# Attention's PSUM banks: three for scores and two for the other units, in place of two and three

## What was changed

One of the eight banks moves from the units (G) to the scores (S). The score matmul and the mask operation go round three banks, the units go round two, and the two waits that guard the banks follow.

```diff
-        S = banks[0:2]
-        T = banks[2:4]
-        C = banks[4]
-        G = banks[5:8]
+        S = banks[0:3]
+        T = banks[3:5]
+        C = banks[5]
+        G = banks[6:8]
...
         def bank(par, name):
-            return G[ORDER.index(name) % 3]
+            return G[ORDER.index(name) % 2]
...
                 if piece == 0 and not (isinstance(b, int) and b == -1 and ORDER.index(name) < 2):
-                    pe.wait_ge(g_free, unit(b, name) - 2)
+                    pe.wait_ge(g_free, unit(b, name) - 1)
...
-                            if not isinstance(b, int) or b > 0 or p >= 2:
-                                pe.wait_ge(s_done, n - 1)
-                            pe.matmul(S[p % 2][:, :], stack[0:SR, hd, 0, P * tq:P * tq + P], stack[0:SR, hd, 1, :],
+                            if n >= 3:
+                                pe.wait_ge(s_done, n - 2)
+                            pe.matmul(S[n % 3][:, :], stack[0:SR, hd, 0, P * tq:P * tq + P], stack[0:SR, hd, 1, :],
                                       start=True, stop=True).then_inc(s_full, 1)
...
-                            dve.tensor_tensor_reduce(pf[r][:, :], S[p % 2][:, :], bias_q[1 - par][:, tq, :], -SCALE,
+                            dve.tensor_tensor_reduce(pf[r][:, :], S[n % 3][:, :], bias_q[1 - par][:, tq, :], -SCALE,
```

## The program it belongs to

```python
def _L0_gnn_ref(x, adj, Wq, Wk, Wv, Wg, bg):        # NH = 8 heads of DK = 32
    q = (x @ Wq.T).reshape(b, n, NH, DK)
    k = (x @ Wk.T).reshape(b, n, NH, DK)
    v = (x @ Wv.T).reshape(b, n, NH, DK)
    scores = jnp.einsum('bqhd,bkhd->bhqk', q, k) / jnp.sqrt(jnp.float32(DK))
    scores = jnp.where((adj != 0)[:, None, :, :], scores, -jnp.inf)
    attn = jax.nn.softmax(scores, axis=-1)
    c = jnp.einsum('bhqk,bkhd->bqhd', attn, v).reshape(b, n, h)
    gate = jax.nn.sigmoid(jnp.concatenate([c, x], axis=2) @ Wg.T + bg)
    return gate * x + (1.0 - gate) * c

x = x + _L0_gnn_ref(_layernorm(x), adj, ...)
x = x + _L0_ffn_ref(_layernorm(x), ...)
```

## Baseline

| | |
|---|---|
| time, median of 3 runs | 2016.8 us (2015.73 to 2018.67) |
| profiled execution, its own time | 2023.47 us |
| its span in the profile | 2021.8 us |
| TensorE busy (matmul) | 1850.0 us, 92% |
| VectorE busy | 1340.7 us, 66% |
| ScalarE busy | 1120.9 us, 55% |
| GpSimd busy | 980.8 us, 49% |
| granted clock, mean | 0.975 |
| first and last score matmul start | 40.2 and 962.4 us |
| score matmuls | 512, median 479 ns |

### Profiler output for the unedited kernel

One profiled execution on the slowest core, in us unless ns is written; L12 is line 12 of the kernel. 1 busy time (PEld: TensorE's weight loads), 2 busy tenths in 40 slices (PEclk: granted clock), 3 DMA queues, 4 the chain that ended last, 5 costly groups with the idle time before them and its releaser, 6 DMA issues. The chain is left out here.

```text
span 2021.8 us, 36393 instructions
## 1 busy us (share of the span) xinstructions
PE 1850.0 (92%) x12793; PEld 1543.5 (76%) x12793; DVE 1340.7 (66%) x3002; ACT 1120.9 (55%) x2503; POOL 980.8 (49%) x648
## 2 busy tenths in 40 slices
PE   3899999999999999999579999999999999999996
PEld 2677777777777777777458888888888888888885
DVE  2577667667776776776364444567777777777772
ACT  2887778777777777787133333334444334434442
POOL 1134343334434433443344000368777787777774
PEclk8999999999999999999779999999999999999998
DMA  4434555444455544543245222355555555555552
GB/s 122 110 107 141 168 155 153 133 146 133 134 153 158 154 135 141 142 135 102 74 161 174 95 94 94 134 170 153 132 137 154 157 156 141 140 139 157 157 126 32
DMA packets 143347, 272.92 MB, mean 135 GB/s; under 512 B 15680, under 2 KB 94656, under 8 KB 138176
## 3 DMA queue, kind: packets, MB, share of 16 engines
q1 hardware_dynamic: 113024, 228.84, 36.7%
q0 software_dynamic: 30144, 41.77, 10.3%
HBM read 143.85 MB, written 76.36 MB: 109 GB/s over the span
## 5 line engine op out<-in xcount | busy, mean ns | idle before, releaser
L748 DVE CUSTOM_DVE_ANT_0 pf<-bank,bias_q 128x512 f32<-128x512 f32 x512 | 350.7, 687 | 271.4 <-PE bank L425 261.6
L1025 POOL TENSOR_TENSOR wl<-raw,wh 128x1024 fp32r<-128x1024 f32 x120 | 309.3, 2769 | 327.5 <-DVE wh L1290 327.5
L1316 DVE TENSOR_TENSOR al<-am,ah 128x512 fp32r<-128x512 f32 x220 | 324.6, 1475 | 153.7 <-ACT ah L1258 153.7
L552 ACT ACTIVATE pf<-pf,nmax 128x512 f32<-128x512 f32 x512 | 373.8, 730 | 45.2 <-DVE nmax L748 43.5
L1258 ACT ACTIVATE ah<-am 128x512 fp32r<-128x512 f32 x220 | 139.1, 632 | 399.4 <-DVE am L1314 399.4
L1168 PE MATMUL fbank<-xh,wh 128*128 128x512 f32 x880 | 348.0, 396 | 12.4 <-DVE xl L1305 12.4
L1169 PE MATMUL fbank<-xl,wh 128*128 128x512 f32 x880 | 347.9, 395 | 0.0
L1170 PE MATMUL fbank<-xh,wl 128*128 128x512 f32 x880 | 347.8, 395 | 0.0
L435 PE MATMUL bank<-ident,pf 128*128 128x128 f32 x2048 | 315.3, 277 | 18.2 <-ACT pt L540 18.0
L540 ACT ACTIVATE pt<-bank 128x512 f32<-128x512 f32 x512 | 307.6, 601 | 14.2 <-PE bank L435 13.7
L435 PEld LDWEIGHTS bank<-ident,pf 128*128 128x128 f32 x2048 | 256.6, 142 | 74.4 <-issue 23.5
(11 more groups left out here) (177 smaller groups left out, 3339.1 us busy)
## 6 DMA issues: line engine op xcount, KB each, us to landing
raw<-in_w_all SPq DMA_DIRECT2D x39, 1536.0 KB, 8.4
stack<-qk SPq DMA_DIRECT2D x384, 128.0 KB, 2.3
xb<-xg_dram SPq DMA_DIRECT2D x39, 520.0 KB, 4.4
adj_i<-in_adj SPq DMA_DIRECT2D x32, 512.0 KB, 5.2
xn<-in_x SPq DMA_DIRECT2D x16, 512.0 KB, 5.3
xn_dram<-xn SPq DMA_DIRECT2D x16, 512.0 KB, 3.0
xp<-in_x SPq DMA_DIRECT2D x16, 512.0 KB, 6.4
xnp<-xn_dram SPq DMA_DIRECT2D x16, 512.0 KB, 7.7
```

Source lines behind the costliest of these rows:

```text
L552: act.activation(pf[i][:, :], pf[i][:, :], ACT.Exp, bias=nmax[:, i:i + 1], scale=-1.0, accum_out=den[:, g, tq, j:j + 1]).then_inc(p_exp, 1)
L748: dve.tensor_tensor_reduce(pf[r][:, :], S[p % 2][:, :], bias_q[1 - par][:, tq, :], -SCALE, -3.0 * MASKED, ALU.add, ALU.min, nmax[:, r:r + ...
L1025: pool.tensor_tensor(wl[s][:, c], raw[s][:, c], f32(wh[s][:, c]), ALU.subtract).then_inc(s_wl, 1)
L1316: dve.tensor_tensor(al[s][:, m, :], am[m % 2][:, :], f32(ah[s][:, m, :]), ALU.subtract).then_inc(s_al, 1)
```

## Measured

The kernel now needs 3.0% more time.

The changed kernel takes 2078.2 us (median of 8 runs, 2074.89 to 2081.31) against 2016.47 us (8 runs) for the kernel before: a ratio of 1.0304, 95% interval 1.029 to 1.0317. It is 62 us slower, twice the 30 us that were predicted.

What follows compares the result with a forecast made beforehand. TensorE was taken to bound attention. R0's 14 x 2.2 = 31 us, under 1 us for batch 1 and an allowance of 2 us gave 2016.8 + 30 = 2047; the forecast was 2046 us, range 2032 to 2054.

Steps and rivals of the forecast that it cites:

- the 30 us that were predicted: Whole kernel: the summed loss in attention, added to 2016.8 us to give 2047 us; slower was given 0.90.
- That the third score bank gives the changed kernel nothing: Attention scores: waits of 1.5 us per batch go, but TensorE then stands at R0, as VectorE gets nothing earlier.
- That TensorE stands at C1 and R0 until VectorE has emptied their banks: Attention: C1 waits for V1's copy (521.2 us), R0 for C0's low half (523.6), 2.2 us later than before.
- 31 for R0: Attention: R0 runs in full in 14 of the 16 batches, each 2.2 us later, 31 us.
- under 1 for batch 1: Batch 1 of attention, C1 without R0: 2.1 us later, 1.5 back, under 1 us lost.
- That no later wait takes the shift in: Batch behind R0: next score matmul and Z0 shift by the same 2.2 us; no later wait seems long enough.
- 2 us for that and for a slightly better granted clock: Whole kernel: an allowance of 2 us for later waits taking in some shift and for a slightly better clock.
- The strongest way to the other side: Attention: VectorE's queue moves forward, C0 and V1 are freed in time, 22 us gained, about 1995 us; faster 0.05.

## Review

### Why the change cost twice what was predicted

**What caused the loss.** In each batch TensorE comes to the second half of the V projection (V1), the two transposes of the attention output (C0, C1), the router's sums (R0) and the first piece of the gate (Z0), in this order; "C0 to Z0" is the time from the start of the one to the start of the other. The kernel became 62 us slower (2016.5 to 2078.2) because the units lost their third bank, and not through anything at the scores: with the banks left as they were and only the stricter wait put in, so that each unit waits for the emptying of the unit two before it, the kernel took 2075.4 us against 2023.0, a ratio of 1.027. TensorE then has to wait, in each batch, for VectorE to empty V1 ahead of C1 and C0 ahead of R0. Half of the loss is this waiting, 2.3 us a batch. The other half is TensorE's clock: at the end of the 2.76 us that TensorE waits ahead of C1, or just behind, it falls to 1.2 GHz in each of batches 1 to 14, for 6.8 us, which costs another 2.0 us a batch.

**That the third score bank gives the changed kernel nothing, as VectorE sets the time there: right.** The prediction held that the waits at the score matmuls would go, and that TensorE would only come sooner to R0. They went from 25.8 to 1.5 us, and the wait in front of C1 is 2.76 us where it is 0.54 and 1.96 without the third bank. From C0 to Z0 a batch takes 12.9 to 13.2 us with or without it.

**That TensorE stands at C1 and R0 until VectorE has emptied their banks, and that this costs 2.2 us a batch: right in mechanism and size.** With ten matmuls of no use put in place of the wait at C1, so that the clock stayed full between C0 and Z0, this stretch took 11.01 us against 8.70, 2.31 more. With the stricter wait for R0 alone, and the clock full, it took 10.97. Summed over the batches that is 32.5 us, where the prediction had 31 for R0 and under 1 for batch 1.

**That no later wait takes the shift in: right.** From Z0 to the start of the next batch's first unit a batch takes 32.0 to 32.1 us in every kernel measured, the last of attention aside.

**"2 us for that and for a slightly better granted clock": this is the step that failed.** The prediction took 2 us off its sum for later waits and the clock together, so it counted the clock as a small gain, and priced a wait at its own length. The granted clock went the other way, from 0.98 to 0.94 between 150 and 950 us; over attention from 100 us on, the time at 1.2 GHz went from 27.3 to 112.6 us. With the wait ahead of C1 filled with work, the 14 low stretches at it vanished and C0 to Z0 fell from 13.0 to 11.0 us; summed, from 62.3 to 32.5 us over the kernel before. So the missing term is 29.8 us, as large as the one that was counted. Only a part of it came back in the total (ratio 1.021 in place of 1.030), since the clock then fell more often at another place. The sum itself gave 2047 us and the forecast says 2046, which changes nothing. The signs were in the trace of before. There, the same 1.5 us of waiting came in two pieces of 0.57 and 0.93 us with work between them, and the clock did not fall in that place once; its six low stretches all stood behind L, the router's first unit of the batch, where a wait of 0.64 us comes ahead of matmuls of 8 columns, and made those batches 1.6 to 3.2 us longer. The change put these pieces and the new wait together in one, and TensorE's work from C0 on fell from 2.50 to 1.36 us in 4. The page "TensorE: Matmul & The Clock Gate" of the Trainium skill, section "A second HAM failure mode: psum-queue depth-cycling", says that cycling through PSUM banks with small idle times between groups of matmuls can make the clock go back and forth, at a cost in throughput. This case's trace agrees in that a wait for a PSUM bank, once a batch, goes with 14 falls to 1.2 GHz; but the wait is one of 2.76 us, and the smaller ones of 0.57 and 0.93 us were followed by none in that place.

**The strongest way to the other side, that VectorE moves forward with the earlier scores and the 1.5 us a batch are kept: it did not happen.** In the changed kernel VectorE copies V1 away 3.3 us behind the start of C0, as before, and is busy for 3.97 of the 4 us from C0 on both before and after. With the two waits removed by other means (V1 in another bank, R0 one position later) and the third bank kept, the kernel took 2015.9 us against 2020.1, a ratio of 0.998 with an interval that ends at 1.0. There VectorE did move forward, by 0.6 us a batch (57.5 to 56.9 us where the clock stays full), and not by the 1.5 us of the waits at the scores: it had no more than 0.81 us of idle time in that stretch to give up.

**What stays open.** What decides in which batch the clock falls isn't settled. When the low stretch at C1 was taken away, one stood behind L in each of 14 batches, where the changed kernel had four, and when that place was filled too, four stayed there and five appeared behind R0's wait. With the stricter wait for C1 alone and with the filled wait at C1, the batches from 3 to 13 took 61.4 to 61.8 us each, with the low stretches at almost the same place of every batch; no run shows why. The total with both places filled, 2059.7 us (ratio 1.020, 1.016 to 1.024), still has 34.1 us at 1.2 GHz in it. The time with the clock full throughout was not measured as a total, only batch by batch: 60.3 us against 57.5, of which 0.5 is the added work.

### What to carry to other kernels

Before a buffer is taken from one ring and given to another, list for each user of the shrunk ring who empties the buffer two steps back and when in that engine's order; a wait that the trace shows at the grown ring can be only the place where TensorE meets an engine that would hold it up a moment later anyway. A wait on TensorE can have two prices, its length and the clock behind it: when a change gathers several short waits into one of 2 to 3 us, look at the granted clock in slices of a few us around it, and count the work behind it at 1.2 GHz as well. The mean over a page's slice hides this; a busy time that grows with the same instructions shows it.

### What the runs showed of the hardware

- A wait of TensorE of 2.76 us, with 1.36 us of work in 4, went with 6.8 us at 1.2 GHz in 14 of 14 batches, which began in its last 0.7 us or up to 1.2 us behind it; waits of 0.57 and 0.93 us in the kernel before, with 2.50 us of work in 4, were not followed by any. With the stricter wait for C1 alone, waits of 0.57 and 1.96 us were followed by 3.4 us at 1.2 GHz in 14 of 14. With the stricter wait for R0 alone, a wait of 2.09 us behind the 0.57 and 0.93 went with a fall in 6 of 13 batches (2 to 14) and not in 7: the length of the wait alone doesn't decide.
- At 1.2 GHz the 32 matmuls of 128x256 on 128x32 weights took 3.64 us against 1.93, the 96x512 score matmul 0.78 against 0.48, four 128x128 transposes 1.06 against 0.60.
- Ten matmuls whose results nobody reads, 2.56 us inside the wait, kept the clock at 2.4 GHz there and made the kernel faster than the changed one (2066.9 us, a ratio of 1.021 against 1.030), although they are pure added work.
- With the 14 low stretches at C1 removed, the ones behind L went from 4 to 14 batches: a fall taken away in one place can come back in another.
